# An adaLN block with 16-head attention and a soft mixture of eight experts: b2's tiers, one score product and two ScalarE copies change their places

## What was changed

b2's masks, rank product and tiers move from steps 37, 38 and 38 to steps 31, 32 and 33; |b2| is kept in another tile. In steps 32 to 34 the third transposed score product goes ahead of the raw first-layer product on TensorE. On ScalarE the copy of the maxima goes ahead of the step's second exp in step 32, and the copy of the last A's transposes goes behind the first of the first four gelus instead of behind the fourth. VectorE makes the first pair's logits ahead of the step's last division instead of at the end of step 37. The last first-layer product of the perturbed expert's first pass moves from step 38 to step 39. The computation is the same.

```diff
--- before.py
+++ after.py
@@ -50,7 +50,7 @@
 K_STAT = int(P * FF * 0.1 / 2)
 K_B1 = int(FF * 0.1 / 2)
 K_B2 = int(D * 0.1 / 2)
-ROWS_STEP, VEC_STEP, SIZE_STEP, BIAS_STEP, WO_STEP = -7, -4, 6, 38, 5
+ROWS_STEP, VEC_STEP, SIZE_STEP, BIAS_STEP, WO_STEP = -7, -4, 6, 32, 5
 ROW_DMAS = 4
 T_END = AT_Y + G * (B - 1) + 1
 
@@ -72,7 +72,7 @@
 L_STEP = 34
 F1_ORDER = (0, 2, 1, 3, 4, 5, 6, 7)
 F1_LATE = F1_ORDER[2:]
-F1_STEPS = {36: (0,), 37: (1,), 38: (2, 3)}
+F1_STEPS = {36: (0,), 37: (1,), 38: (2,), 39: (3,)}
 NF = 4
 assert len(SLOT) == NBITS and SLOT[-1] < W1_STEP
 NPAIR = B // 2
@@ -191,7 +191,7 @@
         rowt = n2[0:B, 0:2, :]
         beta_w = n2[:, 2, :]
         b1a = b1_bc
-        b2a = n2[:, 3, :]
+        b2a = yt_flat[:, 0:D]
 
         banks = [ctx.enter_context(nc.psum_tensor(f"bank{i}", [P, 512], F32)) for i in range(8)]
         psS, psE, psO, psU, psQ, psX = banks[0:2], banks[2:4], banks[4], banks[5], banks[6], banks[7]
@@ -534,6 +534,12 @@
                     act.wait_ge(q["pv_done"], e - 1)
                 act.activation(PT[:, e % 2, j], psE[u % 2][:, :], ACT.Exp).then_inc(q["exp_done"], 1)
 
+            def at_copy(b):
+                act.wait_ge(q["at_done"], b + 1)
+                if b:
+                    act.wait_ge(q["y_done"], b)
+                act.activation(AT[:, :], psX[:, 0:S], ACT.Copy).then_inc(q["at_out"], 1)
+
             def sign_count(n, col, w):
                 act.wait_ge(q["cand_done"], n + 1)
                 if n:
@@ -554,9 +560,9 @@
                     act.wait_ge(q["lg_psum"], p)
                 act.activation(lgT[:, :], (psE[1] if p else psX)[0:NE, :], ACT.Copy).then_inc(q["lgT_out"], 1)
 
-            def gelus(n):
+            def gelus(n, chunks=range(NC)):
                 p, w = n // 2, n % 2
-                for ch in range(NC):
+                for ch in chunks:
                     if n == 0 and ch == 0:
                         act.wait_ge(q["raw_act"], NC)
                     elif n == 2 and ch == 0:
@@ -574,11 +580,8 @@
             for t in range(T_FIRST, T_END):
                 n = sel_bit(t)
                 b = batch_at(t - 1, AT_OT)
-                if b is not None:
-                    act.wait_ge(q["at_done"], b + 1)
-                    if b:
-                        act.wait_ge(q["y_done"], b)
-                    act.activation(AT[:, :], psX[:, 0:S], ACT.Copy).then_inc(q["at_out"], 1)
+                if b is not None and b < B - 1:
+                    at_copy(b)
                 if n is not None:
                     sign_count(n, 2, w1a)
                 if n is not None:
@@ -622,14 +625,14 @@
                 if t == L_STEP + 1:
                     c_act_l(0)
                 exp_unit(t, 0)
-                if t >= B * G:
-                    exp_unit(t, 1)
                 b = batch_at(t, AT_NMT)
                 if b is not None:
                     act.wait_ge(q["nmT_done"], b + 1)
                     if b >= 2:
                         act.wait_ge(mrow_in[b % 2], 16 * (b // 2))
                     act.activation(nmT[:, b % 2, :], psO[0:2 * NH, 0:S], ACT.Copy).then_inc(q["nmr_done"], 1)
+                if t >= B * G:
+                    exp_unit(t, 1)
                 b, g, e = lagged(t, E_LAG + 1)
                 if b is not None:
                     act.wait_ge(q["pv_done"], e + 1)
@@ -639,9 +642,9 @@
                 if t < B * G:
                     exp_unit(t, 1)
                 exp_unit(t, 2)
-                if t == FFN_STEP:
-                    gelus(0)
-
+            gelus(0, (0,))
+            at_copy(B - 1)
+            gelus(0, range(1, NC))
             for n in range(1, 2 * NPAIR):
                 gelus(n)
                 if n == 1:
@@ -894,9 +897,9 @@
                 if n is not None and alone(n) and t >= E_LAG:
                     total(n)
                 s_unit(t, 2)
+                e_unit(t, 2)
                 if t in AHEAD and t >= B * G:
                     f1_ahead(*AHEAD[t])
-                e_unit(t, 2)
                 ut(t)
                 b = batch_at(t, AT_OT)
                 if b is not None:
@@ -1287,6 +1290,8 @@
                 b = batch_at(t + 1, AT_NMT)
                 if b is not None:
                     split_maxima(b)
+                if t == FFN_STEP:
+                    router_logits(0)
                 b, g, e = lagged(t, E_LAG + 1)
                 if b is not None:
                     v.wait_ge(q["ut_done"], e + 1)
@@ -1333,9 +1338,7 @@
                     find_tiers(w2a[:, :], cur[:, 1:2], cur[:, 3:4])
                 if t == W2_STEP + 1:
                     perturb(flat(w2_sb), flat(w2p))
-                if t == FFN_STEP:
-                    router_logits(0)
-                if t == BIAS_STEP:
+                if t == BIAS_STEP + 1:
                     perturb_b2()
             second_use(B - 1)
             router_stats(B - 1)
```

## The computation

```python
h = _layernorm(x) * (1 + ca) + sa
x = x + ga * attn(h, W_qkv, W_o)          # 16 heads of 8, alibi, causal softmax in f32
h = _layernorm(x) * (1 + cb) + sb
x = x + gb * ffn(h)

def _perturb_attractive(w):               # for W1, b1, W2, b2
    a = jnp.abs(w); s = jnp.sort(a.ravel()); n = s.shape[0]
    k = max(1, int(n * 0.1 / 2))
    tier = jnp.where(a >= s[n - k], -1.0, jnp.where(a <= s[k - 1], 1.0, 0.0))
    return w + 0.8 * w * tier

# ffn
probs = softmax((layernorm(x) * ln_gamma + ln_beta) @ Wr + br)
act = gelu(einsum(x, W1s) + b1s)          # expert 0 clean, experts 1..7 perturbed
y = einsum(act, W2s) + b2s
out = einsum(probs, y)
```

## The kernel as it stood

| what | value |
|---|---|
| time, median of 3 runs | 265.03 us (265.03 to 265.92) |
| the profiled execution's own time | 265.75 us |
| its span in the profile | 263.9 us |
| busy: PE, DVE, ACT, POOL | 215.3, 203.5, 162.0, 142.5 us |
| mean granted TensorE clock of the span | 0.954 |
| PE busy in 180 to 190 / 190 to 200 / 200 to 210 us | 8.07 / 8.47 / 6.09 us |
| PE busy in 210 to 220 / 220 to 240 us | 10.00 / 20.00 us |
| granted clock from 170 to 240 us | 1.00 |

### Its profile

One profiled execution on the slowest core, in us unless ns is written; L12 is line 12 of the kernel. 1 busy time (PEld: TensorE's weight loads), 2 busy tenths in 40 slices (PEclk: granted clock), 3 DMA queues, 4 the chain that ended last, 5 costly groups with the idle time before them and its releaser, 6 DMA issues.

```text
span 263.9 us, 5418 instructions
## 1 busy us (share of the span) xinstructions
PE 215.3 (82%) x1783; PEld 147.8 (56%) x1799; DVE 203.5 (77%) x647; ACT 162.0 (61%) x371; POOL 142.5 (54%) x232
## 2 busy tenths in 40 slices
PE   0866678877987878769987988997895799999994
PEld 0435455745665555547655745664442559576783
DVE  1578699799989999996998887985575767754374
ACT  2065776596997787846866876885567271543230
POOL 8611041383896984986756524553856926190520
PEclk9999985599999999986999899999999999999999
DMA  6423797643824703702612600000000000100011
GB/s 164 114 79 127 187 223 192 164 113 84 204 78 137 184 20 105 201 2 82 156 27 83 182 4 0 6 0 5 0 4 0 0 0 5 37 24 18 1 40 40
DMA packets 19473, 20.43 MB, mean 77 GB/s; under 512 B 1399, under 2 KB 17414, under 8 KB 18382
## 3 DMA queue, kind: packets, MB, share of 16 engines
q1 hardware_dynamic: 18758, 19.76, 28.6%
q10 hardware_dynamic: 688, 0.33, 0.4%
HBM read 14.70 MB, written 5.26 MB: 76 GB/s over the span
## 4 chain that ended last, share of the span: by engine, by line
PE 50%; DVE 30%; issue 8%; ACT 7%; DMA 2%; POOL 1%; ACTq 0%; DVEq 0%; POOLq 0%
PE bank L860 11%; PE bank L842 7%; DVE nmax L1100 6%; DVE msk L1071 6%; PE bank L759 4%; PE bank L929 3%; ACT msk L541 3%; PE bank L716 2%; PE bank L738 2%; DVE nmax L1096 2%; ACT PT L535 2%; PE bank L825 2%; PE bank L712 2%; DMA yt<-in_w_o 2%; PE bank L871 2%
## 5 line engine op out<-in xcount | busy, mean ns | idle before, releaser
L481 POOL TENSOR_SCALAR_AFFINE_SELECT PT<-PT 128x256 f32<-128x256 f32 (+1 forms) x96 | 46.4, 494 | 46.9 <-ACT PT L535 45.4
L535 ACT ACTIVATE PT<-bank 128x512 f32<-128x512 f32 x96 | 55.1, 599 | 13.0 <-PE bank L733 6.6
L1100 DVE TENSOR_REDUCE nmax<-bank 128x2 f32<-128x512 f32 x64 | 43.4, 683 | 4.4 <-PE bank L716 4.1
L453 POOL TENSOR_TENSOR ex<-eul,lg 128x32 f32<-128x32 f32 x4 | 21.9, 5466 | 24.0 <-DVE lg L1162 24.0
L541 ACT ACTIVATE msk<-w2a,cand 128x512 bf16<-128x512 f32 x46 | 32.7, 715 | 0.0
L712 PE MATMUL bank<-mask 128*128 128x256 bf16 x64 | 19.4, 303 | 11.5 <-DVE nmax L1100 8.2
L716 PE MATMUL bank<-Ks,Qs 78*128 78x256 bf16 x128 | 27.8, 303 | 0.0
L541 ACT ACTIVATE msk<-w1a,cand 128x512 bf16<-128x512 f32 x31 | 22.4, 723 | 8.7 <-DVE cand L1083 8.7
L638 ACT ACTIVATE U<-bank 128x256 f32<-128x256 f32 x32 | 12.4, 386 | 23.1 <-PE bank L764 23.1
L738 PE MATMUL bank<-Qs,Ks 80*128 80x256 bf16 x128 | 25.6, 282 | 0.8 <-ACT PT L535 0.6
L1096 DVE TENSOR_REDUCE nmax<-bank 128x4 f32<-128x512 f32 x32 | 21.6, 677 | 3.2 <-PE bank L709 3.0
(11 more groups left out here) (190 smaller groups left out, 519.2 us busy)
## 6 DMA issues: line engine op xcount, KB each, us to landing
Qs<-parts SPq DMA_DIRECT2D x7, 576.0 KB
Ks<-parts SPq DMA_DIRECT2D x7, 576.0 KB
parts<-part SPq DMA_DIRECT2D x8, 384.0 KB, 2.9
rows_bc<-rows_out SPq DMA_DIRECT2D x8, 192.0 KB, 7.5
x_all<-in_x SPq DMA_DIRECT2D x8, 128.0 KB, 6.6
parts<-part SPq DMA_DIRECT2D x8, 128.0 KB, 3.3
out<-ob SPq DMA_DIRECT2D x3, 256.0 KB, 2.3
Qs<-parts SPq DMA_DIRECT2D x4, 144.0 KB
```

The lines of the kernel that those rows point to most:

```text
L481: gp.affine_select(out=v, in_=v, compare_op=ALU.is_ge, fill=0.0, base=0, pattern=[[0, v.shape[1]], [1, P]], channel_multiplier=-1).then_in ...
L535: act.activation(PT[:, e % 2, j], psE[u % 2][:, :], ACT.Exp).then_inc(q["exp_done"], 1)
L1100: ve.tensor_reduce(nmax[:, b % 2, 1, h:h + 2], bank.rearrange("p (h k) -> p h k", h=2), axis=AX.X, op=ALU.max, negate=True).then_inc(q["ma ...
```

## A guess before measuring

TensorE working in order, with bank X as the lock, was taken to bound the kernel where the change acts; 4.2 us in the tail plus net 0.5 us in steps 32 to 34 gave 4.7 us: 260.3 us, range 258.9 to 262.3.

## Timing with the edit

Run time went down by 1.3%.

The changed kernel took 262.5 us (median of 8 runs, 261.07 to 265.09) beside 265.93 us for the kernel before in the same comparison: a ratio of 0.9872, 95% interval 0.9837 to 0.9907. It is faster by 1.3%, about 3.4 us. Ratios and intervals here go by executions in the fast state alone, medians in us by all of them. The forecast was a shift of 4.7 us, a ratio of 0.982; that lies outside the interval, and 262.5 us lies just above the stated range.

The account below looks back on a forecast made before the run.

Parts of the forecast that it names:

- The main cause of the gain: Steps 38 and 39: b2's chain, router's read and three gelus leave the last projection's path; second-layer product starts 4.2 us earlier.
- Dense behind it: After the first second-layer product: TensorE is dense to the end, so a shift there passes through.
- The failed step: Steps 32 to 34: gains of 0.5 and 0.5 us against some 0.5 us given back, net 0.5 us.
- The maxima's copy: Steps 32 to 34: copying the maxima ahead of an exp takes about 0.5 us from a 1.08 us wait.
- the third score ahead of the raw product: Steps 32 to 34: exp and select finish sooner, but TensorE is nearly full; worth 0.5 us in all.
- What b2's tiers give back: Steps 33 and 34: b2's tiers follow w1's on VectorE and hold bank X before the transposes; some 0.5 us back.
- The feared case: Feed-forward tail: GpSimd's 5.56 us power delays normalization, VectorE's first combine and the third second-layer product; 264.5 us.

## Afterwards

### Why the prediction was right in the tail and too high in the sum

**The main cause of the gain: right.** In steps 38 and 39, the last of attention, the output projection of the last batch stood behind two readers of one PSUM bank (bank X, `psX`): the copy of A's transposes, behind four gelus on ScalarE, and b2's five tier operations on VectorE. The first second-layer product stood behind that projection in TensorE's program order. The forecast was 4.2 us from taking both away; from the first perturbed first-layer product to that second-layer product it was 10.69 us and became 6.56 us, 4.13 us less. With b2's part alone put back the projection waited 2.87 us for the tiers, this stretch was 10.65 us again, and the kernel was at 0.9997 of the time before (0.9952 to 1.0041). With the copy alone put back behind four gelus the projection waited 1.76 us for it and the stretch was 7.97 us, 1.41 us longer than in the changed kernel; that kernel was at 1.0012 (0.9972 to 1.0052), and its profile lost another 1.5 us to TensorE's clock in steps 35 and 36, whose code was that of the changed kernel. So b2's tiers were the larger lock and the copy the smaller. No run undoes the earlier logits, the copy of the maxima or the later last first-layer product by itself.

**Dense behind it: right.** The rest of the feed-forward part took 55.86 us against 55.73 us, so the 4.13 us passed to the end.

**The failed step: a net gain of 0.5 us in steps 32 to 34.** The forecast was 4.7 us in all, 4.2 in the tail and 0.5 in these steps; the timed runs showed 3.4 us. For these steps the prediction set 1.0 us of gain (0.5 from the copy of the maxima, 0.5 from the third score product ahead of the raw product) against 0.5 us given back by b2's tiers. From step 31's raw first-layer product to the first perturbed one in step 36 the changed kernel took 20.06 us (11.57 + 8.49) against 19.05 us (11.81 + 7.24): a loss of 1.0 us. With b2's part alone put back it was 16.99 us (9.81 + 7.18). So the two gains were worth 2.06 us together, and b2's move cost 3.07 us here, where 0.5 was forecast.
- The gain was under-sized. The maxima's copy gave 0.48 us as forecast; the third score ahead of the raw product gave 1.43 us, not about 0.5: its exp and select now run beside the raw product, and from one product with V to the next it is 2.80 and 2.63 us where it was 3.29 and 3.57 us. The forecast had counted only TensorE's recorded waits there (0.35 us and less each). By step 34 the lead was 1.91 us.
- What b2's tiers give back was under-sized most. On VectorE they end behind w1's tiers, and the next user of bank X, the transposes of A in step 34, waited 1.60 us for the last of them: a lead of 0.24 us was left, so 1.67 us were given back where 0.5 was forecast. With the old order of score and raw product the wait was 0.81 us and those transposes came 0.73 us later, so of the earlier score's 1.43 us about half arrived and the rest was waited away.
- TensorE's clock was left out. Behind the 1.60 us wait the granted clock fell to 0.51 and 0.63 over 4 us, and the stretch to step 36 took 8.49 us where it was 7.24 us before. The clock fell in steps 35 and 36 in all three profiles with that wait and stayed at 1.00 there in those where the wait was 0.81 us or gone. With the old score order, and no fall, the sum was 0.57 us shorter than with the earlier score, though the timed runs (ratios 0.9872 and 0.9901, intervals overlapping) don't part the two.

The account: -4.13 in the tail, -0.24 up to A's transposes, +1.25 behind them, +0.13 in the rest: -2.99 us in the profiles, beside some 3.4 us (1.3%, interval 0.9% to 1.6%) in the timed runs.

What shows that the hold on bank X did this, and not VectorE's longer step: with b2's tiers ahead of w1's in the same step, and nothing else moved, VectorE's work is equal, the wait and the fall of the clock are gone, and the time from step 31 on is 80.21 us instead of 82.48. This rests on one profile of each; the timed runs (ratio 0.9834, 0.9736 to 0.9933, against 0.9872, 0.9837 to 0.9907) don't part them. VectorE's length costs the smaller part: in step 36 TensorE then waits 0.97 us for it, where it waited 0.18 us for ScalarE before.

The Trainium skill, "PSUM — Partial Sum Buffer", section "Engine vs sequencer instructions", says that matmuls start and complete in program order. The traces agree: the second-layer product's gelus were done 4.5 us ahead of its start before the change (203.72 against 208.17), and it stood behind a projection that has nothing to do with it.

The Trainium skill, "TensorE: Matmul & The Clock Gate", section "HAM oscillation — how this bites in real kernels", tells of a kernel whose clock halves again and again behind the waits for DMA between its bursts of products. The traces here agree in kind, with waits for VectorE: the granted clock was 0.51 behind the 1.60 us wait for b2's tiers, and 0.50 behind the 2.87 us wait in the tail of the kernel with b2's part put back.

**The feared case: no cost.** The prediction's way to no gain was that GpSimd's power operation of the router's softmax delays VectorE's first combine, and with it the third second-layer product. The power (5.44 us) now runs ahead of the last batch's normalization, and VectorE waits 3.63 us for that, but the combine ended about 1 us ahead of the product (0.3 was forecast), which started without a wait.

### What to carry to other kernels

A PSUM bank that many users claim in turn is a lock in program order: when work is moved earlier, look at who claims the same bank next, and put the operations that release it ahead of others in their engine's queue. Look also at where the release is signalled: here the bank's semaphore stands on the fifth tier operation while only the first two read the bank, and by the rows signalling behind the second would have freed it 1.25 us earlier (an estimate; no run tried it). A gain between the start of the releasing engine's chain and such a lock turns into waiting, and here a clock that fell behind the longer wait cost more than the rest of the gain brought; size the terms together, not one by one. And count a shift from an instruction that the change can't touch: here 1.6 us of a 4.6 us shorter span lay ahead of the change.

### What the runs showed of the hardware

Behind a recorded wait of 1.60 us the granted clock fell to the 1.2 GHz level in all three profiles that have it (in the first, PE was busy for 1.04 of the 3 us around the wait); behind a wait of 0.81 us at the same place it stayed at 1.00. Before the change two waits of 1.81 and 1.42 us in the tail, with products between them, brought no fall (granted clock 1.00 from 200 to 212 us), so the length of one wait doesn't decide it, and what does is left open. The fall in steps 35 and 36 cost between 1.2 and 2.8 us, for the same code up to that point.
